# A graph network's fourth layer: linear attention beside two edge passes, table transfers in two parts, scatters in other stages

## Chip, cores and metric

The kernel runs on one core of a Trainium2 chip. The metric is the device time of one execution in microseconds (us); lower is better.

## What is computed

Four layers over 3125 nodes with 256 features and 50000 edges. Each layer adds a graph convolution and a global attention of the normed rows, then a feed-forward part. The change is mostly in the fourth layer (L3), whose convolution and attention both start from the same `xn`:

```python
def _hconv(x, W, b, src, dst, n):
    xt = x @ W
    m = segment_sum(xt[src], dst, num_segments=n) * Binv[:, None]
    out = segment_sum(m[dst], src, num_segments=n) * Dinv[:, None]
    return out + b
h = _prelu(_hconv(xn, W1, b1, src, dst, n), a)
h = _prelu(_hconv(h, W2, b2, src, dst, n) + xn, a)

q, k = elu(xn @ Wq.T) + 1, elu(xn @ Wk.T) + 1        # 8 heads of 32; v = xn @ Wv.T
D_inv = 1.0 / maximum(q @ k.sum(nodes), 1e-06)
context = einsum('bhnd,bhne->bhde', k, v)
mix = (q @ context * D_inv) @ Wproj.T + bproj

x = x + h + mix
x = x + ffn(layernorm(x))
```

## The kernel before

Nodes lie in 25 tiles of 125 rows (`TP` = 125, `NT` = 25), with `x` and the normed rows in SBUF, and a copy of a stage's rows in a DRAM table from which the edges gather. The transposed normed rows are kept as `x_t`. Stages are blocks that follow each other with a barrier; inside a block each engine has its own program, synchronised by semaphores.

**Edge passes.** `sum_edges` (L418) sums table rows over the edges. The edges are sorted by the node they go to and padded to 416 groups of 128. GpSimd gathers 128 rows with one indirect DMA (L459), four of them (`K` = 4) are a batch, so a pass has `Q` = 104 batches, and `NB` = 8 batch buffers. ScalarE makes a batch's list of row numbers (`number`, L471) once the buffer's earlier gather, eight batches before, has landed. VectorE makes a 128 x 125 pick matrix for each group (`choose`, L512), TensorE multiplies it with the gathered rows (`add_up`, L496), and VectorE adds the product to the tile's sums (`collect`, L522). A convolution has two passes: by destination (`by_dst`) and by source (`by_src`), and the fourth layer has two convolutions, so four passes. Between passes `small_rows` multiplies and stores the sums to DRAM (`edges_table`).

**Slots.** `run_slots` (L41) sets the order within every engine: a phase with lag 3 works in slot s on piece s−3, and the phases of a slot run in the order of the list. What is beside a pass adds its own phases to each engine's list, behind the pass's phases of the same slot. In layer 1 `NodeOrder` is such a companion of one pass.

**Attention.** `attention()` (L1308) in two parts: first, tile by tile, keys and values (`kv_p`), the exponential of the keys' negative part, and the totals over all nodes (k times v, 128 x 257 for each half); then queries, the product with the totals, division, transpose, output product, and the sum into `x`. In layer 3 it is called after the second convolution (`l3_mix`).

**Transfers.** SyncE issues the plain ones. A table of 125 x 25 x 256 goes in one DMA in `small_rows` (L1913 to L1925), a norm's rows tile by tile (L656, 125 x 256), the answers of the experts in `combine` (L1174, 125 x 5 x 256). GpSimd scatters edge records one group at a time by indirect DMA (`Scatters`, L198), 16 in a round; rounds are hung beside other stages: `dst_groups.prepare` 13, `gat_groups.prepare` 3, layer 0's attention 4 and 5.

**max_edges** (layer 2, L1740) takes the maximum over edges; VectorE scans sorted rows between breaks that TensorE spreads over 128 rows with a product of ones and `steps` (L1828).

## Time and profile before

| | |
|---|---|
| median of 3 runs | 9032.87 us (9025.22 to 9044.38) |
| profiled execution, its own time | 9021.96 us |
| its span | 9020.2 us |
| mean granted TensorE clock | 0.751 of full speed |
| layer 3 edge passes (first to last gather) | 5999.3 to 6520.4, 6571.9 to 7092.9, 7199.8 to 7720.9, 7772.0 to 8292.7 us |
| layer 3 attention | 8420.3 to 8614.1 us |
| combines | 59.0, 30.8, 59.0 and 59.0 us (the last 8932.3 to 8991.3) |
| destination grouping | 106.9 to 499.9 us, its last scatter at 449 |
| layer 0 attention, first half | 686.0 to 785.9 us, VectorE done at 755.5, last scatter at 783 |
| second half | 790.0 to 918.4 us, last scatter at 912 |
| SyncE's wait for the small row table of layer 2's gate | 9.8 us |

The rows further down come from the profiled execution. Its span is the time between the first and the last instruction; a stage's time is read by its window.

### The profile page before, as it was taken

Reading aid. Unit: us, or ns where it says so; the run is one execution under the profiler, and the core shown is the slowest. Engines: PE = TensorE matmul, PEld = TensorE weight load, DVE = VectorE, ACT = ScalarE, POOL = GpSimd, SP = SyncE. Lnnn points to the kernel's source line nnn. Section 1 sums busy time; section 2 is a strip of 40 time slices with the busy share of each in tenths; the row PEclk is TensorE's granted clock in tenths of the full one; section 3 lists DMA queues with packets and bytes.
Section 4 is the critical chain, followed back from the end, with each engine's and each line's share of the span. In section 5 each row is a group of like instructions: output and inputs, shape, how many; then the busy total and the mean of one; then the engine's idle time right before and its main releaser. Section 6 shows DMA issues by size and latency. Waiting matters only on the chain. (4 is left out here: it accounts for less than half of the span.)

```text
span 9020.2 us, 116817 instructions
## 1 busy us (share of the span) xinstructions
PE 5291.9 (59%) x23086; PEld 3678.4 (41%) x23146; DVE 4606.1 (51%) x12553; ACT 2123.5 (24%) x6536; POOL 4310.4 (48%) x4372
## 2 busy tenths in 40 slices
PE   2726677374778556886685443835545455455644
PEld 0104223273455434775473343723333333333433
DVE  8954565533663335876524434345545455454542
ACT  1012555242443212443234211300000000000221
POOL 4737664032773243662346500437667377575013
PEclk6968888686778658997885555967777777677877
DMA  0111332112331222221001000223333333333012
GB/s 11 4 35 8 90 89 69 57 48 79 105 104 27 68 65 67 84 85 30 11 17 9 7 0 0 78 88 105 97 103 105 71 105 105 95 105 96 8 57 89
DMA packets 318791, 557.97 MB, mean 62 GB/s; under 512 B 111730, under 2 KB 206452, under 8 KB 318196
## 3 DMA queue, kind: packets, MB, share of 16 engines
q0 software_dynamic: 190848, 444.00, 18.9%
q1 hardware_dynamic: 127732, 111.69, 3.8%
q8 instruction: 67, 1.10, 0.1%
q14 instruction: 144, 1.18, 0.0%
HBM read 483.88 MB, written 69.69 MB: 61 GB/s over the span
## 5 line engine op out<-in xcount | busy, mean ns | idle before, releaser
L496 PE MATMUL l_edges_psum<-l_edges_rows,l_edges_pick 128*125 128x256 f32 (+1 forms) x4160 | 1500.4, 524 | 1100.7 <-issue 668.3
L496 PEld LDWEIGHTS l_edges_psum<-l_edges_rows,l_edges_pick 128*125 128x125 f32 x4160 | 1022.7, 258 | 1527.3 <-issue 1119.5
L522 DVE TENSOR_TENSOR l_conv_sums<-l_conv_sums,l_edges_psum 125x257 f32 (+1 forms) x1664 | 702.3, 422 | 914.7 <-issue 513.1
L459 POOL DMA_INDIRECT l_edges_rows<-l_rows,l_edges_index x832 | 789.4, 949 | 459.5 <-issue 231.9
L459 POOL DMA_INDIRECT l_edges_rows<-l_table_edges,l_edges_index x832 | 788.8, 948 | 355.5 <-issue 244.0
L522 DVE TENSOR_TENSOR l_sums<-l_sums,l_edges_psum 125x512 f32 (+1 forms) x832 | 460.2, 553 | 379.4 <-issue 317.1
L198 POOL DMA_INDIRECT src_groups_record_slots<-src_groups_rec_s,src_groups_slot_s x400 | 519.2, 1298 | 232.9 <-issue 117.1
L1785 POOL DMA_INDIRECT l_edges_rows<-l_messages,l_edges_index x416 | 415.3, 998 | 333.1 <-ACT l_edges_index L1797 215.0
L496 PE MATMUL l_edges_psum<-l_edges_scaled,l_edges_pick 128*125 128x512 f32 x832 | 434.3, 677 | 194.1 <-DVE l_edges_pick L512 162.7
L459 POOL DMA_INDIRECT l_edges_rows<-l_table_nodes,l_edges_index x416 | 394.7, 949 | 245.1 <-issue 123.1
L459 POOL DMA_INDIRECT l_edges_rows<-l_table_mid,l_edges_index x416 | 394.7, 949 | 233.4 <-issue 121.5
L478 ACT ACTIVATE l_edges_scaled<-l_edges_rows,by_src_records 128x256 f32<-128x256 f32 x832 | 343.1, 494 | 261.4 <-PE l_edges_psum L496 251.7
L198 POOL DMA_INDIRECT gat_groups_record_slots<-gat_groups_rec_s,gat_groups_slot_s x256 | 253.8, 991 | 288.2 <-DMA gat_groups_rec_s<-gat_groups_rec 217.2
L2003 POOL DMA_INDIRECT l2f_gat_gathered_rows<-l2f_rows,l2f_edges_index x280 | 268.4, 959 | 218.0 <-DVE l2f_edges_index L2129 138.2
L496 PEld LDWEIGHTS l_edges_psum<-l_edges_scaled,l_edges_pick 128*125 128x125 f32 x832 | 171.1, 214 | 456.8 <-DVE l_edges_pick L512 230.3
L512 DVE TENSOR_SCALAR l_edges_pick<-col,by_src_records 128x125 f32<-128x125 f32 x1248 | 281.1, 306 | 104.7 <-issue 90.1
L1057 POOL DMA_INDIRECT l2f_experts_rows<-l2f_normed,l2f_source_i x52 | 52.1, 1002 | 566.0 <-SPq L1032 544.8
L471 ACT CAST l_edges_index<-by_src_records 128x4 int32 (+1 forms) x312 | 58.2, 191 | 1112.7 <-DMA l_edges_rows<-l_table_edges,l_edges_index 928.0
L1853 PE MATMUL l_edges_out_p<-l_edges_back_s,l_edges_pick 128*125 128x256 f32 x832 | 276.1, 423 | 74.0 <-DVEq L1903 70.6
L512 DVE TENSOR_SCALAR l_edges_pick<-col,by_dst_records 128x125 f32<-128x125 f32 x1248 | 280.6, 305 | 64.6 <-issue 59.0
L471 ACT CAST l_edges_index<-by_dst_records 128x4 int32 (+1 forms) x312 | 60.1, 198 | 984.8 <-DMA l_edges_rows<-l_table_nodes,l_edges_index 464.8
L1884 DVE TENSOR_TENSOR_SCAN l_edges_scanned<-l_edges_break_s,l_edges_turned_p 128x512 f32<-128x512 f32 x208 | 242.6, 1208 | 52.0 <-issue 41.6
(948 smaller groups left out, 11179.9 us busy)
## 6 DMA issues: line engine op xcount, KB each, us to landing
l_edges_rows<-l_rows,l_edges_index POOLq DMA_INDIRECT x832, 2.7
l_edges_rows<-l_table_edges,l_edges_index POOLq DMA_INDIRECT x832, 2.8
l0f_e_w<-in_L_ffn_W SPq DMA_DIRECT2D x16, 512.0 KB, 9.9
l_edges_rows<-l_messages,l_edges_index POOLq DMA_INDIRECT x416, 2.7
l_edges_rows<-l_table_nodes,l_edges_index POOLq DMA_INDIRECT x416
l_edges_rows<-l_table_mid,l_edges_index POOLq DMA_INDIRECT x416, 2.8
src_groups_record_slots<-src_groups_rec_s,src_groups_slot_s POOLq DMA_INDIRECT x400, 2.6
l_rows<-l_norm_out_s SPq DMA_DIRECT2D x50, 125.0 KB
```

What stands on the lines that cost most here:

```text
L198: self.core.nc.gpsimd.indirect_dma_start(out=self.record_slots, out_offset=bass.IndirectOffsetOnAxis(ap=self.slot_s[:, b, k:k + 1].bitcast ...
L459: nc.gpsimd.indirect_dma_start(out=rows[:, j, k, 0:D], out_offset=None, in_=table, in_offset=bass.IndirectOffsetOnAxis(ap=index[:, j, k:k ...
L471: nc.scalar.copy(index[:, j, :], records[:, bass.ds(q * K, K), 0]).then_inc(indexed, 1)
L478: ins = nc.scalar.activation(scaled[:, j % NP, k, i * D:(i + 1) * D], rows[:, j, k, :], ACT.Copy, scale=records[:, bass.ds(q * K + k, 1), ...
L496: ins = nc.tensor.matmul(psum[0:TP, j % NP, k, 0:W], pick[:, j % 4, k, :], source, start=True, stop=True)
L512: ins = v.tensor_scalar(pick[:, j % 4, k, :], core.col[:, 0:TP], records[:, bass.ds(q * K + k, 1), 1], None, ALU.is_equal)
L522: v.tensor_tensor(total, total, psum[0:TP, j % NP, k, 0:W].unsqueeze(1), ALU.add)
L1057: nc.gpsimd.indirect_dma_start(out=rows[:, s % NB, :], out_offset=None, in_=table, in_offset=bass.IndirectOffsetOnAxis(ap=to.source_i[:, s ...
L1785: nc.gpsimd.indirect_dma_start(out=rows[:, j, k, :], out_offset=None, in_=table, in_offset=bass.IndirectOffsetOnAxis(ap=index[:, j, k:k + ...
L1853: nc.tensor.matmul(out_p[0:TP, k, :], pick[:, j % 2, k, :], back_s[:, j % 2, k, :], start=True, stop=True)
L1884: ins = v.tensor_tensor_scan(scanned[:, j % 2, h, :], break_s[:, j % 2, :, :].rearrange("p k e -> p (k e)"), turned_p[:, h, :], -FAR, ALU. ...
L2003: nc.gpsimd.indirect_dma_start(out=gathered_rows[:, t, 0:20], out_offset=None, in_=table, in_offset=bass.IndirectOffsetOnAxis(ap=index[:, ...
```

## The change

1. The call of `linear_attention` in layer 3 is gone. `MixTotals` (keys, values, totals) runs beside the second convolution's first pass, `MixRows` (queries, output, sum into `x`) beside its second, one tile every four batches. Their buffers lie in `sums_t`, which is free then, each PSUM buffer is single. SyncE loads the four weights at the first pass's start, and TensorE waits for them ahead of its loop.
2. Plain DMAs over 125 rows become two, of 112 and 13 rows.
3. Rounds of scatters: `dst_groups.prepare` 13 to 16, layer 0's attention 4 and 5 to 3 and 3.
4. `max_edges`: the spreading product has bf16 operands in place of fp32.

```diff
@@ sum_edges: the companion may issue DMAs and has an end
+        if beside is not None:
+            @block.sync
+            def _(sp):
+                beside.sync(sp)
...
+            if beside is not None:
+                beside.vector_end(dve)
@@ layer_norm
-                sp.dma_start(table[at(t), :], out_s[:, j, :]).then_inc(rows_stored[j], 16)
+                sp.dma_start(table[bass.ds(t * TP, 112), :], out_s[0:112, j, :]).then_inc(rows_stored[j], 16)
+                sp.dma_start(table[bass.ds(t * TP + 112, 13), :], out_s[112:TP, j, :]).then_inc(rows_stored[j], 16)
@@ combine
-                    sp.dma_start(answer[:, k, i * U:(i + 1) * U, :], across(answers[first:first + U * TP, :])).then_inc(landed[k][i], 16)
+                    for mine, rows in in_parts(answer[:, k, i * U:(i + 1) * U, :], across(answers[first:first + U * TP, :])):
+                        sp.dma_start(mine, rows).then_inc(landed[k][i], 16)
@@ new
+def every_fourth(phase):
+    def run(q, j):
+        if j % 4 == 0 and not (isinstance(q, int) and q < 4):
+            phase(q, (q - j) // 8 * 2 + j // 4 - 1, j // 4)
+    return run
+
+def wait_for_tile(eng, sem, q, before):
+    if not (isinstance(q, int) and q < 4 * before + 4):
+        eng.wait_ge(sem, q - 4 * before)
@@ MixTotals
+        def stage(q, t, b):
+            wait_for_tile(act, self.kv_made, q, 2)
+            nc.scalar.copy(self.staged[:, b, :, :], self.x_t[:, :, at(t)]).then_inc(self.sources_staged, 4)
+        def exp(q, t, b):
+            act.wait_ge(self.below_made, q)
+            nc.scalar.activation(self.exp_s[:, b, :], self.below_s[:, b, :], ACT.Exp).then_inc(self.exp_made, 4)
+        return [(1, every_fourth(stage)), (4, every_fourth(exp))]
...
+        pe.wait_ge(self.landed, 16 * len(self.weights.loads))
...
+        return [(2, every_fourth(products)), (6, every_fourth(totals))]
...
+        def take(q, t, b):
+            dve.wait_ge(self.kv_made, q)
+            wait_for_tile(dve, self.keys_used, q, 2)
+            v.tensor_copy(self.kv_s[:, b, 0:2 * D], self.kv_p[0:TP, :])
+            dve.drain().then_inc(self.kv_taken, 4)
+            v.tensor_scalar(self.below_s[:, b, :], self.kv_s[:, b, 0:D], 0.0, None, ALU.min)
+            dve.drain().then_inc(self.below_made, 4)
...
+        return [(3, every_fourth(take)), (5, every_fourth(join))]
@@ MixRows
+        def turn(q, t, b):
+            pe.wait_ge(self.mixed_done, q)
+            wait_for_tile(pe, self.turned_moved, q, 1)
+            for h in range(KC):
+                ins = nc.tensor.transpose(self.turned_p[:, h * TP:(h + 1) * TP], self.mixed[:, b, h * 128:(h + 1) * 128],
+                                          self.core.ident[0:TP, 0:TP])
+            ins.then_inc(self.turned_made, 4)
...
+        return [(0, every_fourth(queries)), (3, every_fourth(mix)), (5, every_fourth(turn)), (6, every_fourth(output))]
...
+        def split(q, t, b):
+            act.wait_ge(self.q_made, q)
+            wait_for_tile(act, self.queries_done, q, 2)
+            nc.scalar.copy(self.high[...], self.q_p[:, 0:KC * TP]).then_inc(self.high_made, 4)
+        def exp(q, t, b):
+            act.wait_ge(self.q_split, q)
+            nc.scalar.activation(self.low[:, b, :, :], self.low[:, b, :, :], ACT.Exp).then_inc(self.exp_made, 4)
+        def move(q, t, b):
+            act.wait_ge(self.turned_made, q)
+            wait_for_tile(act, self.out_made, q, 2)
+            nc.scalar.copy(self.mixed_t[:, b, :, :], self.turned_p[...]).then_inc(self.turned_moved, 4)
+        return [(1, every_fourth(split)), (2, every_fourth(exp)), (5, every_fourth(move))]
...
+        return [(1, every_fourth(below)), (2, every_fourth(join)), (4, every_fourth(share_out)), (7, every_fourth(add))]
@@ max_edges
-        steps = sb("steps", [128, 2, K, 128])
+        steps = sb("steps", [128, 2, K, 128], BF16)
-                nc.tensor.matmul(break_p[:], core.ones[:], steps[...],
+                nc.tensor.matmul(break_p[:], ones_b[:], steps[...],
@@ new
+def in_parts(first, second):
+    return [(first[0:112], second[0:112]), (first[112:TP], second[112:TP])]
@@ layer0
-                     beside=(Scatters(src_groups, 4), lambda: Scatters(src_groups, 5)))
+                     beside=(Scatters(src_groups, 3), lambda: Scatters(src_groups, 3)))
@@ layer3
+        beside = (MixTotals(core, "l3_mix_totals", x_t, mix, room), MixRows(core, "l3_mix_rows", x_t, mix, room))
...
+                              beside=beside[s] if k == 1 else None)
...
-    linear_attention(core, "l3_mix", x_t, w["L3_mix_Wq"], (w["L3_mix_Wkv"],), w["L3_mix_Wproj"], None, None, w["L3_mix_bproj"], True, "max")
@@ prepare
-        dst_groups.prepare(w["dst"], w["src"], [], Scatters(src_groups, 13))
+        dst_groups.prepare(w["dst"], w["src"], [], Scatters(src_groups, 16))
```

ScalarE in the loop over eight batches of the last pass (`l_edges_1_index` is the list of row numbers; the ISA rows prepare a register for it). Before there is nothing else in the loop:

```order
L471 COPY l_edges_1_index<-by_src_records 128x4
L471 ISA
L471 COPY l_edges_1_index<-by_src_records 128x4
L471 ISA
L471 COPY l_edges_1_index<-by_src_records 128x4
```

Now the loop's first half, one tile's worth of four batches. `L1927` is `split`, `L1931` exp and `L1936` `move`; the companion's buffers are named by the room that they lie in, `l_sums_t`:

```order
L477 ISA
L477 COPY l_edges_1_index<-by_src_records 128x4
L1769 REGISTER_ALU
L1927 COPY l_sums_t<-l_mix_rows_q_p 128x250
L1934 REGISTER_ALU
L1769 REGISTER_ALU
L1936 COPY l_sums_t<-l_mix_rows_turned_p 128x250
L477 ISA
L477 COPY l_edges_1_index<-by_src_records 128x4
L1931 ACTIVATE l_sums_t<-l_sums_t 128x250
L477 ISA
```

A copy out of `turned_p` now stands ahead of the third list of the loop, and an exp ahead of the fourth.

TensorE in the same slots. Before, the loop holds the edge products of one batch after another:

```order
L488 REGISTER_ALU
L496 MATMUL l_edges_1_psum<-l_edges_1_rows,l_edges_1_pick 125x256 x4
L488 REGISTER_ALU
L496 MATMUL l_edges_1_psum<-l_edges_1_rows,l_edges_1_pick 125x256 x4
L488 REGISTER_ALU
```

Now `queries` (L1893), `turn` (L1908), `output` (L1916) and `mix` (L1901) stand behind the edge products of a batch each:

```order
L502 MATMUL l_edges_1_psum<-l_edges_1_rows,l_edges_1_pick 125x256 x4
L1769 REGISTER_ALU
L1893 ISA
L1893 MATMUL l_mix_rows_q_p<-x_t,l_mix_wq 128x125
L1893 ISA
L1893 MATMUL l_mix_rows_q_p<-x_t,l_mix_wq 128x125 x3
L494 REGISTER_ALU
L502 MATMUL l_edges_1_psum<-l_edges_1_rows,l_edges_1_pick 125x256 x4
L1769 REGISTER_ALU
L1908 MATMUL l_mix_rows_turned_p<-ident,l_sums_t 128x125 x2
L494 REGISTER_ALU
L502 MATMUL l_edges_1_psum<-l_edges_1_rows,l_edges_1_pick 125x256 x4
L1916 MATMUL l_mix_rows_out_p<-l_mix_wo,l_sums_t 125x256 x2
L494 REGISTER_ALU
L502 MATMUL l_edges_1_psum<-l_edges_1_rows,l_edges_1_pick 125x256 x4
L1901 MATMUL l_mix_rows_mixed_p<-l_mix_mixing,l_sums_t 125x132 x2
L494 REGISTER_ALU
```

The turn of a tile has moved in behind the edge products of the slot after the one in which the next tile's queries are made.

SyncE in the last combine before:

```order
L1174 DMA l3f_combine_answer<-l3f_answers 125x5x256 x10
```

and now, the first four of its twenty loads:

```order
L1184 DMA l3f_combine_answer<-l3f_answers 112x5x256
L1184 DMA l3f_combine_answer<-l3f_answers 13x5x256
L1184 DMA l3f_combine_answer<-l3f_answers 112x5x256
L1184 DMA l3f_combine_answer<-l3f_answers 13x5x256
```

Each load of 125 rows has become one of 112 and one of 13, one behind the other.

## Rows read from the trace of the kernel before

**Rows 1.** The page: busy time of each engine, with its share.

```profile
PE 5291.9 (59%) x23086; PEld 3678.4 (41%) x23146; DVE 4606.1 (51%) x12553; ACT 2123.5 (24%) x6536; POOL 4310.4 (48%) x4372
```

**Rows 2.** Instructions grouped by line, 7768 to 8306: busy, mean ns, idle before, releasers.

```profile
L459 POOL DMA_INDIRECT l_edges_rows<-l_table_edges,l_edges_index x416 | 394.3, 948 | 177.5 <-issue 121.5 <-ACT l_edges_index L471 51.1 <-PE l_edges_psum L496 4.9
L496 PE MATMUL l_edges_psum<-l_edges_rows,l_edges_pick 128*125 128x256 f32 x832 | 300.6, 525 | 270.4 <-issue 165.9 <-DMA l_edges_rows<-l_table_edges,l_edges_index 53.4 <-DVE l_edges_pick L512 51.0
...
L522 DVE TENSOR_TENSOR l_conv_sums<-l_conv_sums,l_edges_psum 125x256 f32 x416 | 175.4, 422 | 227.1 <-issue 133.3 <-PE l_edges_psum L496 93.4
...
L471 ACT CAST l_edges_index<-by_src_records 128x4 int32 (+1 forms) x104 | 19.8, 197 | 551.9 <-DMA l_edges_rows<-l_table_edges,l_edges_index 463.8 <-PEq L1913 88.1
```

**Rows 3.** Timeline of a batch: start, duration, engine, line, operation.

```profile
6966.57 0.95 POOL L459 DMA_INDIRECT l_edges_rows<-l_table_edges,l_edges_index  x1 [0.30 <-issue]
...
6969.39 1.13 PE L496 MATMUL l_edges_psum<-l_edges_rows,l_edges_pick 128*125 128x257 f32 x3 [3.04 <-issue]
```

**Rows 4.** Timeline at the start of the last pass.

```profile
7771.02 0.88 ACT L471 CAST l_edges_index<-by_src_records 128x4 int32<-128x4 f32 x8 [88.11 <-PEq L1913]
7772.01 0.94 POOL L459 DMA_INDIRECT l_edges_rows<-l_table_edges,l_edges_index  x1 [51.12 <-ACT l_edges_index L471]
```

**Rows 5.** The attention stage: its window, then grouped rows of its parts.

```profile
8420.30:8614.10 193.80, 139.81 (x654) 101.32 (x654) 92.73 (x256) 49.39 (x151) 0.00 (x0) 0.94 0.02 7
...
L1392 DVE COPY l_mix_at_kv_s<-l_mix_at_kv_p 125x512 f32<-125x512 f32 x25 | 17.3, 692 | 33.4 <-PE l_mix_at_kv_p L1358 33.4
L1397 DVE TENSOR_SCALAR l_mix_at_below_s<-l_mix_at_kv_s 125x256 f32<-125x256 f32 x25 | 7.4, 294 | 3.0
L1378 ACT ACTIVATE l_mix_at_exp_s<-l_mix_at_below_s 125x256 f32<-125x256 f32 x25 | 10.4, 417 | 54.9 <-DVEq L1398 54.9
...
L1540 DVE TENSOR_TENSOR l_mix_at_mixed<-l_mix_at_mixed_p,l_mix_at_share 125x128 f32<-125x128 f32 x50 | 12.2, 286 | 2.0
L1524 DVE SCALAR_TENSOR_TENSOR l_mix_at_queries<-l_mix_at_high,l_mix_at_low 128x250 f32<-128x250 f32 x25 | 10.5, 420 | 4.6 <-issue 4.0
L1469 PE MATMUL l_mix_at_turned_p<-ident,l_mix_at_mixed 125*128 125x125 f32 x50 | 9.8, 277 | 0.1
L1504 ACT COPY l_mix_at_mixed_t<-l_mix_at_turned_p 128x250 f32<-128x250 f32 x25 | 9.2, 367 | 32.4 <-PE l_mix_at_turned_p L1469 32.4
```

**Rows 6.** Timeline of VectorE in layer 1's pass beside which nodes are ordered.

```profile
2350.26 0.41 DVE L522 TENSOR_TENSOR l_sums<-l_sums,l_edges_psum 125x256 f32 x1
2350.85 0.42 DVE L522 TENSOR_TENSOR l_sums<-l_sums,l_edges_psum 125x256 f32 x1 [0.17 <-issue]
...
2754.16 0.69 DVE L1721 TENSOR_TENSOR order_dst_perm<-order_dst_twice_col,order_dst_moved_p 128x512 f16<-128x512 f32 x1
...
2755.54 0.41 DVE L522 TENSOR_TENSOR l_sums<-l_sums,l_edges_psum 125x256 f32 x1
```

**Rows 7.** Table by stretch: a transfer of 125 rows, then weight loads (share, GB/s last).

```profile
6543.50:6569.50 26.00, 0.00 (x0) 0.00 (x0) 0.00 (x0) 0.00 (x0) 0.00 (x0) 0.50 0.34 120
...
2982.00:2996.00 14.00, 0.00 (x0) 0.00 (x0) 0.00 (x0) 0.00 (x0) 0.00 (x0) 0.50 0.98 371
```

**Rows 8.** SyncE's waits: total us, times, longest us.

```profile
SPq L1913 <- DMA l_table_edges<-l_conv_sums: 55.5, 2, 27.8
```

**Rows 9.** The last combine: SyncE's loads in the timeline, VectorE grouped.

```profile
8932.28 45.70 SPq L1174 DMA_DIRECT2D l3f_combine_answer<-l3f_answers  x10
...
L1186 DVE SCALAR_TENSOR_TENSOR x<-l3f_combine_answer,l3f_gate,x 125x256 f32<-125x256 f32 x50 | 20.7, 480 | 51.4 <-DMA l3f_combine_answer<-l3f_answers 51.4
```

**Rows 10.** SyncE's timeline in a layer norm.

```profile
8642.33 24.47 SPq L656 DMA_DIRECT2D l3f_rows<-l3f_norm_out_s  x25
```

**Rows 11.** Destination grouping by line, 106.9 to 499.9.

```profile
L198 POOL DMA_INDIRECT src_groups_record_slots<-src_groups_rec_s,src_groups_slot_s x208 | 271.3, 1304 | 70.2 <-issue 63.5 <-DMA src_groups_rec_s<-spare 6.7
```

**Rows 12.** Edge maximum: table by stretch, then one line of it.

```profile
3480.00:4180.00 700.00, 580.00 (x3538) 473.91 (x3538) 545.77 (x846) 286.32 (x728) 415.31 (x416) 0.96 0.29 78
...
L1828 PE MATMUL l_edges_break_p<-l_edges_steps,ones 128*128 128x512 f32 x208 | 117.3, 646 | 7.6 <-ACT l_edges_break_s L1810 5.3 <-ACT l_edges_steps L1804 2.1
```

More of the change, by code:

```diff
@@ L1 @@
+import math
 from contextlib import ExitStack
@@ L1653, in allocate, with sync, vector_end @@
             for n in ("ready", "diag_made", "own_made", "signs_made", "ranks_made", "ordered", "moved", "kept"))
+    def sync(self, sp):
+        pass
+    def vector_end(self, dve):
+        pass
     def scalar_phases(self, act):
@@ L2609, in __call__ @@
     def __call__(self, name, shape, dt=F32):
-        words = int(shape[1]) * (int(shape[2]) if len(shape) > 2 else 1)
+        words = math.prod(int(n) for n in shape[1:])
         tile = self.tensor[0:shape[0], self.used:self.used + words]
@@ L2614, in __call__ @@
             tile = tile.bitcast(dt)
+        if len(shape) == 4:
+            return tile.rearrange("p (t w d) -> p t w d", t=shape[1], w=shape[2])
         return tile.rearrange("p (t w) -> p t w", t=shape[1]) if len(shape) > 2 else tile
@@ L2896, in rate @@
                 v.tensor_copy(best[:], row[:, :, 16:20])
-            small_rows(core, "l2f_rate", rate, [(across(table), row[:])], [
+            small_rows(core, "l2f_rate", rate, in_parts(across(table), row[:]), [
                 (to_src[:], spread(w["L2_ffn_att_src"].rearrange("a c -> (a c)"))),
@@ L2993, in layer3 @@
                 for s, (records, share) in enumerate(sides):
-                    sum_edges(core, f"l3_edges{k}_{s}", source, *records, sums if k == 0 else sums[:, :, 0:D], counted=k == 0)
+                    sum_edges(core, f"l3_edges{k}_{s}", source, *records, sums if k == 0 else sums[:, :, 0:D], counted=k == 0,
+                              beside=beside[s] if k == 1 else None)
                     source = edges_table
@@ L3010, in layer3 @@
                     if s == 0 or k == 0:
-                        small_rows(core, f"l3_shares{k}_{s}", shares, [(across(edges_table), sums[:, :, 0:D])] if s == 0 else ())
+                        small_rows(core, f"l3_shares{k}_{s}", shares, in_parts(across(edges_table), sums[:, :, 0:D]) if s == 0 else ())
                 turn_rows(core, f"l3_turn{k}", sums[:, :, 0:D], sums_t, out_share)
```

151 lines of the change are left out of this document (140 added, 11 removed).

## Prediction

> **What bounds the kernel now.** First the page: in a span of 9020.2 us no engine is busy all through; TensorE is busy 59% and GpSimd 48% [rows 1]. So each stage has to be asked for its own bound. The change touches four kinds.
>
> *Edge passes.* The grouped rows of layer 3's last pass, 538 us long, show GpSimd at 394 us, TensorE at 301 and ScalarE at 20. GpSimd waits for nothing but issue (121.5 us between 416 gathers, 0.30 each), and the others wait in the end for gathered rows [rows 2]. A gather costs 948 ns + 0.30 = 1.25 us, a batch of four 5.0 us, four batches 20.0 us. GpSimd sets the pace; ScalarE only makes index lists, each when the gather eight batches earlier has landed, so GpSimd normally holds about 40 us of stock. Two latencies matter below: from the end of a batch's last gather issue to its landing (TensorE and ScalarE start) 1.9 us, 6966.57 + 0.95 = 6967.52 to 6969.39 [rows 3]; from the start of an index list to the gather that needs it 1.0 us, 7771.02 to 7772.01 [rows 4].
>
> *The attention stage* stands alone: 8420.3 to 8614.1, 193.8 us, GpSimd idle, DMA 2% [rows 5].
>
> *Transfers of 125 rows.* While one runs, nothing else does, and the 16 DMA engines are busy 0.34 at 120 GB/s; a stretch with weight loads of 128 rows shows 0.98 at 371 GB/s [rows 7]. SyncE waits 27.8 us for each such table of 3.2 MB [rows 8].
>
> *Combines* run on DMA too: VectorE is busy 20.7 us and waits 51.4 for the answers, while ten loads take 45.7 us to issue [rows 9].
>
> **The change, part by part**, against the profiled execution's own 9021.96 us (median of the three runs 9032.87, 0.12% above).
>
> 1. *Stage removed:* −193.8 [rows 5].
>
> 2. *MixTotals beside pass one (by destination).* ScalarE's exp of a tile stands in slot q+4 and waits for VectorE's `take` of slot q+3, which is behind the collect of batch q+2. The next index list is behind exp, so GpSimd has stock only for two more batches: 2 × 5.0 + 0.3 = 10.3 us from the end of batch q+2's issues. The chain from there: landing 1.9, its sums on TensorE 2.0 to 3.7 (mean 300.6/104 = 2.9), collect 2.4 (four adds 0.59 apart, 2350.26 to 2350.85 [rows 6]), take and below 0.69 + 0.29 with two drains 1.2 (a part of it after `below` is already with ScalarE), exp 0.42, index 0.20 to GpSimd 1.0 [rows 2 to 5]. Sum 10.2 to 11.4: a stall of 0 to 1.1 us per tile; I take 0.8 × 25 = 20. Work after the loop and four small operations: +3. Together **+23** (0 to 35).
>
> 3. *MixRows beside pass two (by source).* The ScalarE rows of the order decide. In the slot after a tile's, ScalarE does index, `split`, then `move`. `move` waits for TensorE's `turn`, which is written in the same slot behind the edge sums of that slot's batch. These sums wait for gathers that GpSimd has just issued. Until `move` is through, no further index list is made; the stock that GpSimd had is spent. So once per tile GpSimd stands still: landing 1.9, sums 2.9 (2.0 to 3.7), `turn` 2 × 0.28 = 0.55 [rows 5], move 0.37 and semaphores 0.2, next index to gather 1.0 = 6.9, less the 0.30 between gathers that is there anyway: **6.6 us** (5.7 to 7.6). After that three index lists follow at once and the next stand comes a tile later. 24 tiles × 6.6 = 158, and the last tile's output after the loop +4: **+162** (140 to 186). VectorE covers nothing and needs nothing more: in layer 1's pass with an ordering task beside it, 78 batches took 2755.54 − 2350.26 = 405.3 us, 5.2 each, with at least 0.69 of it added work, so it needs at most 4.5 per batch alone [rows 6]; 4 × 4.5 plus MixRows' operations (0.42 + 0.29 + 0.17 + 0.20 + 2 × 0.29 + 2 × 0.42 = 2.5, with drains 3.6) is 21.6, under the 26.6 that the stall makes of four batches.
>
> 4. *Transfers split in 112 + 13 rows.* The trace of before has no transfer of 112 rows. From below: it runs like 125 rows (0.34), and nothing is gained; from above: like those of 128 rows, 3.2 MB at 371 GB/s = 8.6 us, + 1.9 to land as in [rows 3] + 0.8 for the 13 rows = 11.3 instead of 27.8, 16.5 gained. I take the second, since 112 and 128 rows both divide into 16 equal shares and 125 do not; a third of a gain would be −5.5 each. Seven such transfers stand alone (two edge tables, mid store and mid load, messages, x in, out; the row of one stands for them): −115; the smaller row table of layer 2's gate, 9.8 now: −5. Combines: three of 59.0 us and one of 30.8 become bound by VectorE (50 × 0.48 = 24, + 5): 59 → 30 three times, 30.8 → 16.8: −101 [rows 9]. Layer norm stores: 25 in 24.47 us, 0.98 each, where 128 KB at 371 GB/s would take 0.35 [rows 7, 10]; but SyncE must issue twice as many, and the issue then sets the pace. Bounds 0 and −6 a stage; I take −3, for seven stages −21. Together **−242** (−285 to −150, and 0 if the lower bound holds). No other engine works beside the seven, so a gain there is a gain of the whole.
>    The share of 0.34 is that of 5.4 engines in 16 [rows 7]. The Trainium skill (DMA: Bandwidth & Descriptors, "Why a DMA increments its semaphore by 16 and not by 1") says that a transfer uses the largest number up to 16 that divides its outermost size, which gives 5 for 125 and 16 for 112; by that rule the sum above stands.
>
> 5. *Scatters.* Sixteen scatters of 1.49 us are a round of 24 us. Three more rounds in the destination grouping (now 208 scatters, 271.3 us busy and 63.5 of issue between them [rows 11], 1.6 with every wait, 1.49 in a run; the last ends at 449) bring their end to about 521, 21 past the stage's 500. The first half of layer 0's attention loses one round and ends 24 earlier (99.9 us now; its VectorE is done 30 us before its end), the second loses two but is bound by its own work just behind: −4. Net **−6** (−20 to +10).
>
> 6. *bf16 break spreading* in max_edges: 208 products of 646 ns (117.3 us) become cheaper, but VectorE is busy 546 of 700 us beside TensorE's 580, and the two take turns on one chain [rows 12]: **−3** (−15 to 0).
>
> Sum: 9021.96 − 193.8 + 23 + 162 − 242 − 6 − 3 = 8762; at the median's offset of half of 0.12% I write 8767.
>
> **Rivals.**
>
> *A: pass two hides its work.* If `move` did not hold index lists back, VectorE would pace at 20.4 to 21.6 against 20.0: 0 to 38 us, say 20. Time 8762 − 162 + 20 = 8620. For it: GpSimd's idle rows show only issue now, ScalarE is busy 20 us in 538 [rows 2]. Against: the written order, which has no freedom. Chance 0.16.
>
> *B: pass one also runs dry by a batch.* If VectorE's collect is a batch later than reckoned (its slot is longer by take), exp comes 5 us later, 25 × 5 = 120 in place of 20: 8862. Chance 0.09.
>
> *C: the split gives nothing.* Two parts of one table run one behind the other, and 112 rows show 0.34 as 125 did: 8762 + 242 = 9004, within 0.2% of before. For it: nothing with 112 rows was measured. Against: 0.98 for 128 rows. The Trainium skill (same page, "Rules for kernel authors") says of two transfers to disjoint partition halves "Don't bother — they serialize", and by that rule the time would be this one. Chance 0.06.
>
> *D: slower: each added transfer has a price.* The split adds 175 norm stores, 35 combine loads and 8 others, 218. If the parts run no faster and each addition costs what a norm store does now, 24.47/25 = 0.98 us [rows 10], the time is 9004 + 213 = 9217. It decides from (9040 − 9004)/218 = 0.17 us per addition. Against: the issue of one DMA is hidden where SyncE waits 27.8 us. Chance 0.04.
>
> **How the numbers follow.** Forecast (both the stall and the faster transfers) 0.63, its own range 8690 to 8840; A 0.16, B 0.09, C 0.06, D 0.04, the rest 0.02 for something below them all. The predicted time is that of the likeliest, 8767. The range for 8 in 10 takes the likeliest, most of A and most of B: 8600 to 8870; C and D stay out. About 0.2% (18 us) is what a measurement of this kernel can tell from no change. C lies on the bound itself, so it is halved. Faster: 0.63 + 0.16 + 0.09 + 0.03 + 0.02 = 0.93; same 0.03; slower 0.04, which is D.
>
> **What the changed profile would show.** Pass two near 521 + 162 = 683 us with GpSimd's idle at "ACT index" instead of issue, one gap of about 6.9 us in 16 gathers, and ScalarE's `move` waiting for TensorE's turn; pass one near 541. No attention stage after the projection. SyncE's longest waits for tables near 11 us, with the DMA share over 0.8 in them; a combine near 30. The destination grouping 21 longer. The prediction is wrong if ScalarE's index lists stay ahead in pass two (A), if table waits still read 27.8 (C), or if norm stages lengthen (D).

## The result and the profile after

The changed kernel takes 8872.53 us (median of 4 runs, 8836.89 to 8904.45), the kernel before 9029.82 (4 runs beside them, 9025.22 to 9044.38). The ratio is 0.9824, interval [0.9807, 0.9842]: 1.8% faster, where 8767 and a range of 8600 to 8870 were forecast. The direction was right. The time was missed by 105 us, and by 2.5 us at the range's end. The profiled execution of the changed kernel is the quickest of the four, 8836.89 us; so 36 us lie between it and the median, where the forecast had taken 5, and 75 us lie in the sum itself. All comparisons of stages below are of profiled executions.

The page, busy time by engine, answers to [rows 1]:

```profile
span 8835.1 us, 117055 instructions
...
PE 5211.6 (59%) x22931; PEld 3684.7 (42%) x23042; DVE 4610.8 (52%) x12578; ACT 2101.0 (24%) x6511; POOL 4299.3 (49%) x4372
```

No busy time has changed by more than 2%. The change moves work and waits, and busy shares tell nothing of it; the stages do.

The table by stretch of the changed kernel (span, then busy us and count of TensorE, its loads, VectorE, ScalarE and GpSimd, granted clock, DMA share, GB/s): a table transfer, the edge maximum, the second convolution's passes one and two:

```profile
6440.90:6455.00 14.10, 0.00 (x0) 0.00 (x0) 0.00 (x0) 0.00 (x0) 0.00 (x0) 0.50 0.78 227
3395.00:4084.00 689.00, 527.33 (x3383) 468.26 (x3434) 524.85 (x844) 285.88 (x727) 400.77 (x416) 0.93 0.29 79
7069.00:7613.00 544.00, 343.24 (x1008) 234.90 (x1008) 301.28 (x894) 27.92 (x146) 395.41 (x416) 0.79 0.37 102
7652.00:8349.00 697.00, 354.98 (x1254) 277.50 (x1255) 325.64 (x1017) 35.97 (x172) 395.56 (x416) 0.73 0.29 78
```

The edge maximum's gathers take 659.6 us, 13 more than before (646.3), and its clock is 0.93 where [rows 12] have 0.96. (In this one trace 51 records of its matmuls are missing, 3383 for 3434, so its busy TensorE reads too low.) Pass one takes 543.8 us from first to last gather (521.1 before), pass two 696.8 (520.6 before).

**Pass two.** The grouped rows, 7652 to 8352, answer to [rows 2]:

```profile
L465 POOL DMA_INDIRECT l_edges_rows<-l_table_edges,l_edges_index x416 | 395.6, 951 | 340.7 <-ACT l_edges_index L477 219.5 <-issue 121.2
L502 PE MATMUL l_edges_psum<-l_edges_rows,l_edges_pick 128*125 128x256 f32 x824 | 284.2, 504 | 365.2 <-issue 144.2 <-DVE l_edges_pick L518 127.4 <-DMA l_edges_rows<-l_table_edges,l_edges_index 93.6
...
L1936 ACT COPY l_sums_t<-l_mix_rows_turned_p 128x250 f32<-128x250 f32 x24 | 8.8, 367 | 112.4 <-PE l_mix_rows_turned_p L1908 112.4
```

GpSimd now waits for index lists, 219.5 us (39.5 of them before the pass, so 180 inside it), besides the same 121 us of issue. ScalarE's `move` waits 112.4 us for `turn`. One standstill in the timeline:

```profile
7918.26 0.94 POOL L465 DMA_INDIRECT l_edges_rows<-l_table_edges,l_edges_index  x1 [0.30 <-issue]
...
7922.54 1.99 PE L502 MATMUL l_edges_psum<-l_edges_rows,l_edges_pick 128*125 128x256 f32 x8 [2.14 <-DVE l_edges_pick L518]
...
7924.37 0.38 PE L1908 MATMUL l_mix_rows_turned_p<-ident,l_sums_t 125*128 125x125 f32 x2
...
7924.91 0.37 ACT L1936 COPY l_sums_t<-l_mix_rows_turned_p 128x250 f32<-128x250 f32 x1 [3.98 <-PE l_mix_rows_turned_p L1908]
7925.18 0.20 ACT L477 CAST l_edges_index<-by_src_records 128x4 int32 x1
...
7926.32 0.94 POOL L465 DMA_INDIRECT l_edges_rows<-l_table_edges,l_edges_index  x1 [7.11 <-ACT l_edges_index L477]
```

It is the forecast chain link by link: last gather, sums of its batch, turn, move, index list, next gather, 7.11 us in all (6.9 was said). One link was not in the sum: the sums at 7922.54 waited for VectorE's pick matrix, not for the gathered rows.

**Transfers.** SyncE's waits (total, times, longest in us) answer to [rows 8]:

```profile
SPq L2161 <- DMA l_table_edges<-l_conv_sums: 17.1, 2, 8.5
...
SPq L2161 <- DMA out<-x: 7.1, 1, 7.1
...
SPq L2161 <- DMA l2f_rows<-l2f_gat_row: 3.5, 1, 3.5
```

The wait alone misleads. In the timeline the two issues take 5.48 us, where one took 0.27, so from the first issue to the next stage there are 14.4 us (6440.85 to 6455.30), against 28.4 before:

```profile
6440.85 5.48 SPq L2173 DMA_DIRECT2D l_table_edges<-l_conv_sums  x2
6455.30 0.88 ACT L477 CAST l_edges_index<-by_src_records 128x4 int32<-128x4 f32 x8 [74.86 <-PEq L2161]
```

The combine, SyncE's twenty loads in the timeline and VectorE grouped, answers to [rows 9]. From its first issue to the store behind it (8790.98 to 8821.89) it takes 30.9 us, where it took 59:

```profile
8790.98 20.39 SPq L1184 DMA_DIRECT2D l3f_combine_answer<-l3f_answers  x20
...
L1196 DVE SCALAR_TENSOR_TENSOR x<-l3f_combine_answer,l3f_gate,x 125x256 f32<-125x256 f32 x50 | 20.7, 480 | 23.1 <-DMA l3f_combine_answer<-l3f_answers 23.1
```

### The profile page after: what moved, and what is told of

It reads as the page before. It is cut to its first block and busy times, and to the rows that moved or that the text cites. A ratio compares the mean times of both kernels' runs of the same rounds, so it can differ in the third digit from the quotient of the medians.

```text
span 8835.1 us, 117055 instructions
## 1 busy us (share of the span) xinstructions
PE 5211.6 (59%) x22931; PEld 3684.7 (42%) x23042; DVE 4610.8 (52%) x12578; ACT 2101.0 (24%) x6511; POOL 4299.3 (49%) x4372
## 3 DMA queue, kind: packets, MB, share of 16 engines
q0 software_dynamic: 190848, 444.00, 19.2%
## 5 line engine op out<-in xcount | busy, mean ns | idle before, releaser
L502 PE MATMUL l_edges_psum<-l_edges_rows,l_edges_pick 128*125 128x256 f32 (+1 forms) x4160 | 1466.7, 514 | 1113.7 <-issue 573.9
L199 POOL DMA_INDIRECT gat_groups_record_slots<-gat_groups_rec_s,gat_groups_slot_s x256 | 254.0, 992 | 290.2 <-DMA gat_groups_rec_s<-gat_groups_rec 219.5
L287 PE MATMUL dst_groups_placed<-dst_groups_count 125*128 125x416 f16 x800 | 211.2, 347 | 88.3 <-DVE dst_groups_count L392 83.9
L392 DVE TENSOR_SCALAR dst_groups_count<-dst_groups_count,dst_groups_local,spare 125x128 f16<-125x128 f16 x800 | 260.7, 366 | 0.0
```

The lines of the kernel that those rows point to most:

```text
L199: self.core.nc.gpsimd.indirect_dma_start(out=self.record_slots, out_offset=bass.IndirectOffsetOnAxis(ap=self.slot_s[:, b, k:k + 1].bitcast ...
L287: ins = nc.tensor.matmul(placed[:, word, 0:et], part_hot[:, t % NB, word, :], tile_hot[:, t % NB, :], start=t == 0, stop=t == T - 1, skip_ ...
L392: ins = v.tensor_scalar(part_hot[:, t % NB, word, :], col_h[:, 0:128], part_f[:, t:t + 1], rec[:, t:t + 1, word], ALU.is_equal, ALU.mult)
L502: ins = nc.tensor.matmul(psum[0:TP, j % NP, k, 0:W], pick[:, j % 4, k, :], source, start=True, stop=True)
```

## The ledger

Each line is the shift between the two profiles from the start of one stage to the start of the next.

| step | forecast | measured |
|---|---|---|
| attention stage gone | −193.8 | −193.8 |
| pass one, with its end | +23 | +22.7 + 1.9 |
| pass two, with its end | +162 | +176.2 + 3.9 |
| seven tables | −115 | −96 (x in 12.8, messages 14.5, edge tables 2 x 13.5, mid 15.3 and 11.1, out 15.5) |
| gate's small table | −5 | −4 |
| four combines | −101 | −100 |
| scatters with layer 0's norm | −6 − 3 | +22.0 − 24.9 − 13.3 = −16 |
| edge maximum | −3 | +12.9 |
| six other norms, and what is left | −18 | +7 |
| sum | −260 | −185 |

The large and small tables give 20 less than forecast and the norms 25 less, pass two costs 18 more and the edge maximum 16 more, and the scatters give 7 more. These are 20 + 25 + 18 + 16 − 7 = 72 of the 75 us.

## The experiments

Medians are compared with those of the kernel before taken beside them (9020.5 in the first group, 9021.8 in the second, 9024.4 and 9024.5 in the last two).

### again: the changed kernel once more

> The changed kernel unaltered, for its spread and for one more profile on the chip of the two runs beside it. If the spread of 68 us is a matter of the kernel, it comes back (runs from about 8835 to 8905, the granted clock lower in the longer ones), and a profile with a longer span shows pass two and the edge maximum longer. If it was that day's chip, these runs agree within 0.3%.

8854.22 us (five runs, 8841.89 to 8890.20), ratio 0.9821 [0.9804, 0.9839], the same as at first. The spread came back, 48 us, in this second set of runs; the longest run has the lowest granted clock, 0.743, the shortest 0.750. Its profile (8854) has pass two at 698.4 and the edge maximum's gathers at 663.8, 1.6 and 4.2 more than in the first profile; 8.4 us more come in the second half of layer 0's attention. This stretch in again and then in the first profile:

```profile
772.00:899.10 127.10, 77.42 (x445) 67.67 (x443) 56.70 (x176) 34.92 (x100) 60.09 (x48) 0.86 0.08 9
```

```profile
772.00:890.70 118.70, 70.03 (x444) 61.55 (x443) 55.24 (x176) 34.88 (x101) 59.71 (x48) 0.95 0.09 10
```

The same code, 127.1 us at a clock of 0.86 and 118.7 at 0.95.

### lags: ScalarE's phases two slots behind TensorE's

```diff
-        return [(1, every_fourth(stage)), (4, every_fourth(exp))]
+        return [(1, every_fourth(stage)), (5, every_fourth(exp))]
...
-        return [(0, every_fourth(queries)), (3, every_fourth(mix)), (5, every_fourth(turn)), (6, every_fourth(output))]
+        return [(0, every_fourth(queries)), (4, every_fourth(mix)), (6, every_fourth(turn)), (7, every_fourth(output))]
-        return [(1, every_fourth(split)), (2, every_fourth(exp)), (5, every_fourth(move))]
+        return [(2, every_fourth(split)), (4, every_fourth(exp)), (8, every_fourth(move))]
-        return [(1, every_fourth(below)), (2, every_fourth(join)), (4, every_fourth(share_out)), (7, every_fourth(add))]
+        return [(2, every_fourth(below)), (4, every_fourth(join)), (5, every_fourth(share_out)), (8, every_fourth(add))]
```

> The changed kernel with the companion's phases at other lags only, so that ScalarE never waits for something that TensorE makes less than two slots earlier: MixRows split 1 to 2, exp 2 to 4, move 5 to 8, with mix 4, turn 6, output 7, below 2, join 4, share_out 5, add 8; MixTotals exp 4 to 5. Theory 1 (ScalarE's wait holds back the index lists, 7.3 us per tile in pass two and 0.9 in pass one): pass one from 543.8 to about 523, pass two from 696.8 to 521 to 540, the profiled execution from 8837 to about 8640 to 8660, and since TensorE's clock is then off GpSimd's path, the runs lie closer together than the 68 us between 8837 and 8904. Theory 2 (VectorE's added work paces the pass): pass two stays near 690.

8726.95 us (8708.62 to 8742.43), ratio 0.9675 [0.9662, 0.9689], 127 us less than again. Pass two fell from 696.8 to 568.9. That is 128 us for 25 tiles or 5.1 per tile, with nothing changed but who waits for whom when; theory 2, that VectorE's added work alone made the pass long, is out for this part. But 568.9 is not 521 to 540, the profiled execution took 8717 and not 8640 to 8660, and pass one went only from 543.8 to 536.5. Grouped rows of pass two in this run:

```profile
L465 POOL DMA_INDIRECT l_edges_rows<-l_table_edges,l_edges_index x416 | 395.5, 951 | 214.3 <-issue 115.1 <-ACT l_edges_index L477 97.9 <-PE l_edges_psum L502 1.2
L502 PE MATMUL l_edges_psum<-l_edges_rows,l_edges_pick 128*125 128x256 f32 x816 | 290.8, 518 | 191.8 <-DVE l_edges_pick L518 163.2 <-issue 27.0 <-DMA l_edges_rows<-l_table_edges,l_edges_index 1.5
```

TensorE waits for gathered rows 1.5 us and for VectorE's picks 163.2. So behind ScalarE's wait there was a second limit: VectorE needs 44.9 us for eight batches and two tiles of MixRows (the same points of its loop at 7788.0 and 7832.9), 22.45 per tile, against GpSimd's 20.0. In pass one it needs 42.1, 21.05 per tile, and it needs the same 42.1 in the changed kernel and in this run. GpSimd's waits for a list, which were forecast for pass one from ScalarE's exp, are there with either lag. One of them in the changed kernel and then one in this run:

```profile
7281.64 0.94 POOL L465 DMA_INDIRECT l_edges_rows<-l_table_mid,l_edges_index  x1 [0.75 <-ACT l_edges_index L477]
```

```profile
7334.87 0.94 POOL L465 DMA_INDIRECT l_edges_rows<-l_table_mid,l_edges_index  x1 [0.75 <-ACT l_edges_index L477]
```

So exp passes on a delay that it does not make: with exp a slot later VectorE's loop keeps its period. What the later exp gives is a later first wait. In the changed kernel GpSimd first falls behind ahead of gather 37 and loses 21.9 us in all, here ahead of gather 169 and 15.1 us; that is the difference of 7 us. The spread, 34 us, did not narrow as theory 1 wanted.

### move7: one lag alone

```diff
-        return [(1, every_fourth(split)), (2, every_fourth(exp)), (5, every_fourth(move))]
+        return [(1, every_fourth(split)), (2, every_fourth(exp)), (7, every_fourth(move))]
```

> The changed kernel with one number changed, the lag of ScalarE's move from 5 to 7. Theory 1: the wait for turn no longer empties GpSimd's stock, but split (lag 1) still waits for queries in the slot just before; stock 5.3 us against a chain of landing 1.9, sums 2 to 3.7, queries 1.3, copy 0.37, index and start 1.2 = 6.8 to 8.5, so 1.5 to 3.2 us per tile remain and pass two takes 560 to 600 in place of 696.8; pass one stays at 544. Theory 2 (VectorE's work paces): pass two stays near 690.

8736.56 us (four runs, 8732.42 to 8737.78), ratio 0.9683 [0.9668, 0.9698]; pass two 583.9, within the 560 to 600 expected. One number takes 113 of the 128 us away; it was `move` that cost them. But the reason given for what remains was wrong in the main: eight batches take 45.0 us here too (7801.9 to 7846.9), so VectorE paces this version as well. Of the 15 us that remain to lags, some 2 lie in the loop (45.2 for 45.0 on average over its ten turns) and the others mostly at its start: GpSimd first waits ahead of gather 25 here and of gather 101 in lags. Split's wait is a candidate for these; no run separates it.

### best, padded: fp32 again in the edge maximum

```diff
-        steps = sb("steps", [128, 2, K, 128], BF16)
+        steps = sb("steps", [128, 2, K, 128])
...
-                nc.tensor.matmul(break_p[:], ones_b[:], steps[:, j % 2, :, :].rearrange("p k e -> p (k e)"),
+                nc.tensor.matmul(break_p[:], core.ones[:], steps[:, j % 2, :, :].rearrange("p k e -> p (k e)"),
...
-            v.memset(ones_b[:], 1.0)
```

The last line is taken out in best only; padded keeps it.

> The new lags as in the run of that name, and fp32 operands again in the product that spreads the breaks. Theory 3: with bf16 the granted clock of the edge maximum fell from 0.97 to 0.93 and the stage got 13 us longer; so this version is 10 to 15 us faster than the run with the lags alone, about 8630, and its edge maximum takes 646 us from first to last gather. Rival: the clock there differs from run to run anyway, and the two are equal within 10 us.

8763.37 us (8752.63 to 8789.32), ratio 0.9722 [0.9706, 0.9738]: slower than lags by 36 us, against the expectation. Yet the edge maximum did what was said, 646.3 us of gathers against 660.6. The loss is in pass two, 627.9 against 568.9, whose source is the same. VectorE's timeline there shows a gap of 6.22 us:

```profile
7821.36 0.42 DVE L528 TENSOR_TENSOR l_conv_sums<-l_conv_sums,l_edges_psum 125x256 f32 x1 [0.17 <-issue]
7828.00 0.87 DVE L518 TENSOR_SCALAR l_edges_pick<-col,by_src_records 128x125 f32<-128x125 f32 x4 [6.22 <-issue]
```

It is at the loop's backward branch, once in eight batches, ten times: 3 us from the branch to the next instruction and another 2.3 to 2.9 to the one behind it.

> The run best again with one instruction given back: VectorE's memset of the bf16 ones, now unused, so that VectorE's later code lies where it lies in the run lags. Theory 4 (where the code of VectorE's loop lies decides whether its backward branch costs 0.4 or 5.9 us per eight batches): pass two falls from 627.9 back to about 569, with the edge maximum still at 646; the profiled execution about 8700 to 8715. Rival (the fp32 product changes the clock later on): pass two stays near 628 and the time near 8763.

8704.88 us (8693.91 to 8738.94), ratio 0.9663 [0.9643, 0.9683]. One unused memset given back, and pass two is 568.8 again with 0.72 us at the branch, the edge maximum 646.6:

```profile
7862.73 0.42 DVE L528 TENSOR_TENSOR l_conv_sums<-l_conv_sums,l_edges_psum 125x256 f32 x1 [0.17 <-issue]
7863.88 0.92 DVE L518 TENSOR_SCALAR l_edges_pick<-col,by_src_records 128x125 f32<-128x125 f32 x4 [0.72 <-issue]
```

The tables by stretch of the edge maximum, of padded and then of lags (which differ there in the product's type):

```profile
3407.00:4087.00 680.00, 580.15 (x3538) 473.98 (x3538) 528.52 (x844) 286.28 (x727) 408.31 (x416) 0.97 0.29 80
```

```profile
3402.20:4091.00 688.80, 538.41 (x3434) 472.02 (x3434) 524.69 (x843) 286.03 (x727) 400.21 (x416) 0.92 0.29 79
```

TensorE is busy 42 us less with bf16 (a bf16 product is one record in the trace and an fp32 product two, hence 3434 for 3538), and the clock that it is granted is 0.92 of full speed in place of 0.97.

### bf16_alone: the kernel before with the bf16 product only

> The kernel before with bf16 operands in the edge maximum's spreading product, nothing else. Theory 3: TensorE works less there, its granted clock falls from 0.97 to about 0.93, the products and transposes behind it get longer, and the stage is 12 to 17 us longer: about 9034 against 9020.5. Rival: 3 us shorter.

9040.14 us (10 runs) against 9021.78, ratio 1.0020 [1.0011, 1.0030], 18 us slower. Its edge maximum:

```profile
3481.00:4170.00 689.00, 536.13 (x3434) 470.53 (x3434) 524.50 (x843) 286.00 (x727) 400.42 (x416) 0.93 0.28 79
```

The other TensorE work of the stage got longer: in this run as in the changed kernel the output product is at 439 ns for 423 before, and the transposes are at 290 and 284 (288 and 283 in the changed kernel) for 276 and 274. In the tables shown of three kernels with bf16 the clock is 0.92 to 0.93, in padded 0.97. The gathers of this stage take 646 to 649 us in the seven kernels without it and 658 to 664 in the seven with it. That the lower clock is how the product costs time agrees with each of these rows, but nothing was run that changes the clock alone.

### whole: transfers unsplit

```diff
-    return [(first[0:112], second[0:112]), (first[112:TP], second[112:TP])]
+    return [(first[0:TP], second[0:TP])]
```

and the norm stores likewise, with half the semaphore counts.

> The changed kernel with all plain transfers of 125 rows whole again (bulk tables, combines and norm stores). If the split gives what the traces of before and after say, this is slower than the changed kernel by 7 x about 13.5 for the tables, 6 for the small table, 97 for the combines and near 0 for the norms: about 8855 + 197 = 9050, so no faster than before. If the split were worth nothing: 8855.

9047.17 us (10 runs), ratio 1.0028 [1.0019, 1.0037], against 8854.22 for the changed kernel: the split is worth 193 us (187 by the two ratios), where 197 was expected from the ledger and the prediction had 242. Without it the change as a whole is slower than the kernel before: attention beside the passes alone gives back 193.8 and takes 25 + 180.

### small_first: the part of 13 rows first

```diff
-    return [(first[0:112], second[0:112]), (first[112:TP], second[112:TP])]
+    return [(first[112:TP], second[112:TP]), (first[0:112], second[0:112])]
```

> The changed kernel with the part of 13 rows issued ahead of the part of 112 in bulk tables and combines. The table transfers take 14.4 us from first issue to landing where 3.2 MB at 371 GB/s would take 8.6; in the last 4 us the DMA engines are half busy. If that tail is the second, small transfer running alone, the order takes it away and each of seven tables is 1 to 3 us shorter, the time 8840 to 8850 against 8854. If it is the cost of descriptors for two transfers, nothing changes.

8878.73 us (four runs, 8869.12 to 8897.36), ratio 0.9844 [0.9827, 0.9862], 25 us more than again. Neither case that was expected: SyncE's issues are short now, but the transfer takes 19.2 us (6446.76 to 6465.94) for 14.4:

```profile
6446.76 0.77 SPq L2173 DMA_DIRECT2D l_table_edges<-l_conv_sums  x2
6465.94 0.88 ACT L477 CAST l_edges_index<-by_src_records 128x4 int32<-128x4 f32 x8 [79.51 <-PEq L2161]
```

The order costs 4.8 us per table. So the part of 13 rows running alone behind the other is not the tail. Why this order is slower stays open.

### bias_pe and bias_pad: less work for VectorE

```diff
-                ins = nc.tensor.matmul(self.out_p[0:TP, 0:D], ..., start=h == 0, stop=h == KC - 1)
-            ins.then_inc(self.out_made, 4)
+                nc.tensor.matmul(self.out_p[0:TP, 0:D], ..., start=h == 0, stop=False)
+            nc.tensor.matmul(self.out_p[0:TP, 0:D], self.core.ones[0:1, 0:TP], w.bo[0:1, :], start=False, stop=True).then_inc(self.out_made, 4)
...
-            v.tensor_tensor(mine, mine, w.bo[:].unsqueeze(1), ALU.add)
-            dve.drain()
```

> As padded, but MixRows' bias is no longer added by VectorE (0.43 us and a drain of 0.17 per tile) but by TensorE, with a one-row product into the same PSUM sum. Theory 5 (with the new lags VectorE paces pass two at 22.45 us per tile): every tile gets 0.6 us shorter, pass two 555 against 569, the time 10 to 15 us less than padded. Rival (ScalarE's waits still set the pace, or TensorE's): no change in pass two, or longer by TensorE's extra product of 0.4 to 0.5 us. As instructions of VectorE are taken out, the branch of theory 4 may move too; then eight batches get 5 us longer.

8740.46 us, ratio 0.9692 [0.9678, 0.9705], 36 us slower than padded: pass two 608.8, with the long branch again (5.50 us of gap). A small memset more:

> bias_pe with one instruction more on VectorE ahead of the last pass (a small memset of a buffer not yet in use), which puts that pass's loop back on instruction 8846 of VectorE's program, where it is in lags and padded; it is on 8845 in best and bias_pe. Theory 4: the backward branch costs 0.3 us again instead of 2.8 and more, eight batches take 44.9 - 2 x 0.6 = 43.7 us (48.9 in bias_pe), pass two takes 555 to 560 and the time is about 8690. Rival: bias_pe's pass was long for its own reason (the extra product), and this one is as long, 8740.

8751.58 us, ratio 0.9691 [0.9676, 0.9706]; pass two 613.1, and the branch still takes 2.8 to 3.0 us to its next instruction:

```profile
7779.76 0.87 DVE L518 TENSOR_SCALAR l_edges_pick<-col,by_src_records 128x125 f32<-128x125 f32 x4 [5.81 <-issue]
```

This does not refute theory 4, as the loop is not where the expectation puts it. The number 8846 leaves out drains and semaphore instructions, which VectorE's trace has one by one like the others. bias_pe took the addition out of the slots ahead of the loop with its drain, two instructions, and the memset gives one back. Counted with everything in the trace, 34527 instructions of VectorE lie ahead of the loop in padded, 34525 in bias_pe and 34526 here, as in best, which is slow too.

### final: bias_pe with three memsets, scatters as before

```diff
+        for i in range(3):
+            v.memset(self.mixed[:, 0, 8 * i:8 * i + 8], 1.0)
...
-                     beside=(Scatters(src_groups, 3), lambda: Scatters(src_groups, 3)))
+                     beside=(Scatters(src_groups, 4), lambda: Scatters(src_groups, 5)))
...
-        dst_groups.prepare(w["dst"], w["src"], [], Scatters(src_groups, 16))
+        dst_groups.prepare(w["dst"], w["src"], [], Scatters(src_groups, 13))
```

The bias is on TensorE as in bias_pe.

> scatters_back with the bias on TensorE as in bias_pe, and three small memsets ahead of the last pass in place of bias_pad's one, so that the end of VectorE's loop lies on instruction 9071 as in lags, padded and scatters_back (its beginning is then 8848). The branch was slow with ends 9068, 9069 and 9070 and quick with 9071 and 9074; beginnings 8845 and 8846 were slow, 8846 and 8849 quick. If the loop's end decides, the branch costs 0.3 us, eight batches take 43.7 us, pass two about 557 against 568.7, and the time is 8688 against 8701. If it does not (a loop two instructions shorter is slow wherever it lies), pass two is near 610 and the time 8740.

Pass two takes 558.8 us (557 expected), the branch is quick:

```profile
7817.00 0.42 DVE L528 TENSOR_TENSOR l_conv_sums<-l_conv_sums,l_edges_psum 125x256 f32 x1 [0.17 <-issue]
7818.14 0.87 DVE L518 TENSOR_SCALAR l_edges_pick<-col,by_src_records 128x125 f32<-128x125 f32 x4 [0.71 <-issue]
```

Eight batches are 44.1 us for 44.9 in padded. A tile is 0.4 us shorter for 0.6 taken from VectorE, which supports VectorE as the pace. The run does not show that the loop's end decides about the branch: with everything counted 34528 instructions lie ahead of the loop, one more than in padded, so that its beginning would do as well. The whole is 8706.81 us (8695.49 to 8713.50), ratio 0.9647 [0.9634, 0.9660], for 8688 expected; scatters_back has 8701.47, so the 10 us of pass two cannot be seen in the medians.

### scatters_back: padded with the scatters where they were

> padded with the rounds of scatters where they were before the change (13 beside the destination grouping, 4 and 5 beside layer 0's attention). By the ledger of before and after the move cost 22 us in the grouping and gave back 25 and up to 13 in the attention, so this is 5 to 16 us slower than padded, 8710 to 8720. Theory 6 (the moved scatters laid layer 0's second half bare to TensorE's clock, which differs from run to run): the five runs lie within 15 us, not 45. Rival: the spread has another place and stays.

8701.47 us (8698.72 to 8719.11), ratio 0.9646 [0.9632, 0.9660]. Moving the scatters is worth nothing: 3 us the other way than the ledger's 5 to 16, within noise. The destination grouping starts the next stage 21.8 us earlier, and the gain in layer 0 is gone: its first edge pass is 2.5 us later than in padded. The spread is 20 us here, 18 in final and 45 in padded, as theory 6 wants; but move7 has the moved scatters and a spread of 5 in its four runs. So where the spread of the changed kernel comes from stays open.

## Why the prediction was wrong

The step that failed is step 4, the largest term of the sum: the split transfers do run faster, but 242 us were said and 193 measured. Step 3, on which the prediction put most, had the right mechanism and was 18 short. Step 6 had the wrong sign, and the spread of the runs was left out. Together they put the median 2.5 us outside the range.

- **Step 3, pass two: right, mis-sized by 18.** `move` holds the index lists back; 7.11 us are seen for 6.9 said. One lag removes 113 us (move7). The step also said that "VectorE covers nothing and needs nothing more", with at most 21.6 us for four batches: it needs 22.45 by the loop's period in lags. In the changed kernel this makes TensorE wait for picks inside the chain (127.4 us in the row), which was not in its sum. Rival A took 20 us for the pass without ScalarE's wait; in lags it is 48 (568.9 for 520.6).
- **Step 2, pass one: right in size by luck.** +22.7 was measured and 20 said. The wait behind exp is in the trace, about 0.9 us a tile, but exp does not set it: with exp one slot later VectorE's loop keeps its 42.1 us for eight batches, 21.05 per tile. It is VectorE's loop with the added work that paces. Nor does the 20 follow from the step's own terms. As written, 1.9, 2.0 to 3.7, 2.4, 1.2, 0.42, 0.20 and 1.0 make 9.1 to 10.8 us and not 10.2 to 11.4, so a stall of 0.5 at most over the 10.3 of stock. That two numbers agree did not show the mechanism; the run with the lag moved did.
- **Step 4, the split: right that it pays, mis-sized by 49** (242 said, 193 measured). The bound "like 128 rows" was the better one. The seven tables gave 11 to 16 us each instead of 16.5: 3.2 MB move at a share of 0.78, not 0.98, and two issues take 5.48 us. The norm stores gave nothing where 21 was taken. They now pace by SyncE's issue, two per tile, and take longer:

```profile
8502.05 0.40 SPq L665 DMA_DIRECT2D l3f_rows<-l3f_norm_out_s  x1
8502.50 0.34 SPq L664 DMA_DIRECT2D l3f_rows<-l3f_norm_out_s  x1
8502.88 0.40 SPq L665 DMA_DIRECT2D l3f_rows<-l3f_norm_out_s  x1
8503.63 0.33 SPq L664 DMA_DIRECT2D l3f_rows<-l3f_norm_out_s  x1
...
8504.73 0.32 SPq L664 DMA_DIRECT2D l3f_rows<-l3f_norm_out_s  x1
```

  That is 1.1 us from tile to tile (8503.63 to 8504.73), where [rows 10] have 0.98; the 50 issues take 29.1 us, the 25 before took 24.5. Over six norms the stores take 166.4 us for 149.7. This is rival D's sign in small, 0.11 us for each added store, too little for its 0.17. The combines were right to 1 us. Rivals C and D are out, by the runs whole and again. The Trainium skill's rule (DMA: Bandwidth & Descriptors, "Rules for kernel authors") that two transfers to disjoint partition halves are not worth making does not carry over to 125 rows in parts of 112 and 13: the two parts land in 14.4 us and the whole in 28.4. The same page's rule on the number of engines ("Why a DMA increments its semaphore by 16 and not by 1"), 5 for 125 rows and 16 for 112, agrees with the shares of 0.34 and, over the split transfer, 0.78.
- **Step 6, bf16: wrong.** −3 said, with bounds of −15 to 0, and +13 in the ledger, +18 alone. The step priced the product's own time and excluded a loss. With bf16 the stage shows a lower granted clock and every product behind is longer; that the clock is the cause agrees with the rows and is not shown by a run.
- **Step 5, scatters: −16 with a norm in the profiles for −6 and −3 said, but the run that puts them back shows no gain.** A term of some us read from two profiles is within what two runs of one kernel differ by.
- **From profile to median: 36 us, not 5.** The runs of before agree within 0.2%, and the prediction took that for the changed kernel as well. The changed kernel's differ by 0.8%, and those of again by 0.5%. The slower of them have a lower granted clock. With 5 us in place of 36 the median would lie within the range, as the profiled execution does.

## What to carry to other kernels

A companion put beside a paced loop should not make the engine that prepares the pacer's work wait for a result less than two slots old: here one lag number was worth 113 us of a 176 us loss. Before taking such work as hidden, add its operations to the second busiest engine's loop period, drains, register loads and branches included; that engine sets the next bound. A cheaper instruction on TensorE can lengthen its stage, as the bf16 product did by 13 us at a lower granted clock: read that stage's clock, and bound such a term on both sides. A number that comes out right shows no mechanism: pass one's 23 us had another cause than the 23 forecast.

## What the runs showed of the hardware that was not expected

- **A backward branch of 0.3 or of 3 us.** VectorE's loop in pass two takes 5 to 6 us more per turn, depending on where its code lies. The table counts every instruction in VectorE's traces in the order of time, drains and semaphores included and each turn of earlier loops anew; these earlier loops are the same in all these runs, so that a difference of one is one instruction of the code ahead of the loop:

| run | instructions ahead of the loop | in the loop | branch | second pause |
|---|---|---|---|---|
| changed kernel, move7 | 34534 | 273 | 0.2 to 0.3 us | none |
| final | 34528 | 270 | 0.2 to 0.3 us | none |
| lags, padded, scatters_back | 34527 | 274 | 0.2 to 0.3 us | none |
| best | 34526 | 274 | 2.8 to 3.4 us | 2.3 to 2.9 us, ahead of the loop's 2nd instruction |
| bias_pad | 34526 | 270 | 2.8 to 3.0 us | 2.3 to 3.2 us, ahead of its 2nd |
| bias_pe | 34525 | 270 | 2.7 to 3.1 us | 2.2 to 2.5 us, ahead of its 3rd |

  The beginning decides: 34527 or more ahead of the loop is quick, 34526 or less is slow. The end does not, as it comes earlier in final (34797, quick) than in best (34799, slow). The second pause is always ahead of the same place of the program, the instruction behind the first 34527, in all thirty slow turns. Ten turns make 50 to 59 us of pass two (627.9 for 568.8, 608.8 for 558.8); one memset decided it. The Trainium skill (Runtime: NRT & Kernel Launch, "Instruction fetch mechanics") says that instructions are fetched in blocks of 256 ahead of execution, that two blocks are held, and that a taken branch out of these two costs a fetch. The runs fit this with a border between two blocks at that place: a loop of 270 to 274 instructions that begins on the border or just behind lies in two blocks, and one that begins one or two instructions ahead of it lies in three. The fetch itself is in no trace, so that it is the cause is inferred from these places.
- **Two parts, two orders.** 112 + 13 rows land 14.4 us after the first issue, 13 + 112 rows 19.2, one part of 125 rows 28.4.
- **A lower granted clock beside a cheaper product:** 0.97 without and 0.92 with bf16, with 42 us less of TensorE's busy time in a stage of 680 us that takes 14 us longer (646.6 us of gathers in padded, 660.6 in lags).
